# A two-layer transformer block pair: the first attention worked off in four groups of four heads

## The diff under test

The two batches' heads are taken in four groups of four heads (8 steps each). The maxima of a group run beside the exponentials of the group before it, two score tiles to a step, and its maxima are split, transposed and copied when the group begins, through one bank of the accumulator memory (bank 7) that stacks, maxima and outputs share in turn. The second batch's stacks are built by GpSimd and transposed in the steps (STACK_STEP). GpSimd's first eight weight units are held back by three waits on the splits. The scores use 96 rows instead of 128, and the memory behind them is no longer cleared. The bias of the first projection is loaded on ScalarE's queue. The second batch's way out (transposition, four products) stands between the first gate products.

```diff
-STACK_ON_VECTOR = 1
-OT_ON_VECTOR = (2, 3, 4, 5)
+STACKS_ON_VECTOR = (1, 9, 11, 13, 15)
+STACK_STEP = {(0, 1): 8, (0, 3): 9, (1, 0): 10, (1, 2): 11, (2, 1): 12, (2, 3): 13, (3, 0): 14, (3, 2): 15}
+GROUPS = 4
...
-            sp.dma_start(b_qkv[:], bqkv.partition_broadcast(P)).then_inc(got["bqkv"], 16)
-            sp.dma_start(xT0[:, :, N:], xT[1]).then_inc(got_xT[TB], 16)
+            for i in range(2):
+                cols = slice(i * 256, (i + 1) * 256)
+                sp.dma_start(xT0[:, :, N + i * 256:N + (i + 1) * 256], xT[1][:, :, cols]).then_inc(got_xT[TB + i], 16)
+            sp.dma_start(ident16[:], eye16).then_inc(got["eye"], 16)
             sp.dma_start(ident[:], eye).then_inc(got["eye"], 16)
-            sp.dma_start(ident16[:], eye16).then_inc(got["eye"], 16)
...
-            step(ms(o_norm[:, :, HD0 + 1:], 0.0))
-            for a in (QT[0], KT[0], QT[1]):
-                step(ms(a[STACK:P, :, :].bitcast(F32), 0.0))
-            ms(KT[1][STACK:P, :, :].bitcast(F32), 0.0).then_inc(pool_init, 1)
+            ms(o_norm[:, :, HD0 + 1:], 0.0).then_inc(pool_init, 1)
...
-            step(nc.gpsimd.tensor_tensor(rest[:], rest[:], part[:, 1], ALU.subtract))
-            nc.gpsimd.tensor_copy(part[:, 2], rest[:]).then_inc(pool_parts, 1)
+            step(nc.gpsimd.tensor_tensor(part[:, 2], rest[:], part[:, 1], ALU.subtract))
+            for a in range(PARTS):
+                ins = nc.gpsimd.tensor_copy(place(Qst[1][:, :, :, 0:ROWS], a, 0), spread(a, 0))
+            ins.then_inc(pool_stack, 1)
+            pool.wait_ge(pe_T, 7)
+            for a in range(PARTS):
+                ins = nc.gpsimd.tensor_copy(place(Kst[:, :, :, 0:ROWS], a, 1), spread(a, 1))
+            ins.then_inc(pool_stack, 1)
...
+                if u in (0, 3, 6):
+
+                    pool.wait_ge(dve_mparts, u // 3 + 1)
...
+            def transpose_max(group, i):
+                b, g = divmod(group, 2)
+                if i == 0:
+                    pe.wait_ge(dve_mparts, group + 1)
+                    if group == 0:
+                        pe.wait_ge(*stack_read(5))
+                    elif group == 3:
+                        pe.wait_ge(act_oT, 1)
+                    else:
+                        pe.wait_ge(*stack_read(4 * group + 7))
+                else:
+                    pe.wait_ge(act_W, 2 * group + 1)
                 for hh in range(2):
                     for t in range(TB):
                         c = hh * N + t * P
-                        mm = nc.tensor.transpose(bank16((6, 0)[b] + i % 2)[64:STACK, c:c + P],
-                                                 Qst[b][:, t, 2 * i + hh, 64:STACK], ident16[:])
+                        mm = nc.tensor.transpose(bank16(7)[64:STACK, c:c + P],
+                                                 Qst[b][:, t, 4 * g + 2 * i + hh, 64:STACK], ident16[:])
                 mm.then_inc(pe_W, 1)
...
+                if n == 0:
+                    for k in range(2, 8):
+                        pe.wait_ge(*stack_read(k))
+                if i % 2 == 0 and half == 0:
+                    pe.wait_ge(act_W, u + i // 2 + 1)
...
+                    if g == 0:
+                        pe.wait_ge(act_W, 6)
+                    else:
+                        pe.wait_ge(dve_on, 1)
...
+                    pe.wait_ge(dve_max, 64)
                 if t in (2, 3):
-                    pe.wait_ge(dve_xl, t - 1)
+                    pe.wait_ge(dve_z, t - 1)
+                if t == 7:
+                    pe.wait_ge(dve_xl, 4)
...
+                if n < TB:
+                    pe.wait_ge(*((act_W, 8), (dve_z, 3), (dve_z, 4), (dve_xl, 1))[n])
...
-            for t in range(TILES):
+            for t in range(6):
                 project0(t)
-            for i in range(4):
-                transpose_stack(0, i // 2, i % 2)
-            for i in range(H0 * TB):
-                scores_for_max(0, range(i, i + 1))
-                if i < 6:
-                    transpose_stack(0, i + 2, 0)
-                    transpose_stack(0, i + 2, 1)
-                if i >= 16:
-                    transpose_stack(1, (i - 16) // 2, i % 2)
-            scores_for_max(1, range(4))
-            for i in range(4):
-                transpose_max(0, i)
-                scores_for_max(1, range(4 + 2 * i, 6 + 2 * i))
-
-            for u in range(4):
-                for i in range(4):
-                    scores_transposed(u, i)
-                    n = 12 + 2 * (4 * u + i)
-                    scores_for_max(1, range(n, min(n + 2, 32)))
-                    if u:
-                        weigh_values(u - 1, i)
-                    if u == 3:
-                        transpose_max(1, i)
-
-            for u in range(4, 8):
-                for i in range(4):
-                    scores_transposed(u, i)
-                    weigh_values(u - 1, i)
-                    if (u, i) == (5, 0):
-                        output_to_tokens(0)
-                    if (u, i) == (5, 2):
-                        output_to_features(0)
-                    if (u, i) == (5, 3):
-                        output_product(0)
-                        output_product(1)
-                    if (u, i) == (7, 0):
-                        transpose_x(0, 0, 0)
-                        transpose_x(0, 1, 1)
-                    if (u, i) == (7, 2):
-                        output_product(2)
-                        output_product(3)
+            transpose_stack(0)
+            transpose_stack(1)
+            project0(6)
+            scores_for_max(0, range(2))
+            project0(7)
+            for m in range(2, 16):
+                scores_for_max(0, range(m, m + 1))
+                if m % 2 == 1 and m < 14:
+                    transpose_stack(2 + m // 2 - 1)
+
+            def outputs(u, i):
+
+                if (u, i) == (5, 0):
+                    output_to_tokens(0, 0)
+                if (u, i) == (5, 1):
+                    output_to_tokens(0, 1)
+                if (u, i) == (5, 3):
+                    output_to_features(0)
+                if (u, i) == (6, 1):
+                    output_product(0)
+                    output_product(1)
+                if (u, i) == (6, 3):
+                    output_product(2)
+                if (u, i) == (7, 0):
+                    output_product(3)
+                    transpose_x(0, 0, 7)
+                if (u, i) == (7, 2):
+                    transpose_x(0, 1, 0)
+                if (u, i) == (7, 3):
+                    transpose_x(0, 2, 1)
+
+            for group in range(GROUPS):
+                if group < GROUPS - 1:
+                    scores_for_max(group + 1, range(2))
+                transpose_max(group, 0)
+                if group:
+                    weigh_values(2 * group - 1, 0)
+                    weigh_values(2 * group - 1, 1)
+                for i in range(8):
+                    u = 2 * group + i // 4
+                    scores_transposed(u, i % 4)
+                    if i == 0:
+                        transpose_max(group, 1)
+                    if group < GROUPS - 1:
+                        scores_for_max(group + 1, next_maxima(i))
+                    if i < 2 and group:
+                        weigh_values(u - 1, 2 + i)
+                    if i >= 4:
+                        weigh_values(u - 1, i - 4)
+                    if (u, i % 4) in STACK_STEP:
+                        transpose_stack(STACK_STEP[u, i % 4])
+                    outputs(u, i % 4)
             for kt in range(TB):
                 weigh_values(7, kt)
-            output_to_tokens(1)
-            transpose_x(0, 2, 0)
-            transpose_x(0, 3, 1)
-            output_to_features(1)
-            for t in range(TB, TILES):
-                output_product(t)
-
-            gate_up(0, 0)
-            gate_up(0, 1)
+            transpose_x(0, 3, 7)
+            output_to_tokens(1, 0)
+            output_to_tokens(1, 1)
+
+            gate_up(0, 0, True, lambda: output_to_features(1))
+            output_product(4)
+            output_product(5)
+            gate_up(0, 1, True, lambda: output_product(6))
+            output_product(7)
             transpose_x(0, 4, 4)
             transpose_x(0, 5, 5)
             gate_up(0, 2)
...
-            stack_q(0)
+            act.dma_start(b_qkv[:], bqkv.partition_broadcast(P)).then_inc(got["bqkv"], 16)
+            stack_q0()
             for n in range(8):
-                if n != STACK_ON_VECTOR:
+                if n not in STACKS_ON_VECTOR:
                     evacuate_stack(n)
-            stack_k1()
-            stack_q(1)
-            for n in range(8, 16):
-                evacuate_stack(n)
-            for i in range(4):
-                evacuate_max0(i)
-            for u in range(4):
-                for i in range(4):
-                    exponential(u, i)
-                if 1 <= u < 3:
-                    evacuate_output(u - 1)
-            for u in range(4, 8):
-                for i in range(4):
```

(280 more changed lines are left out.)

34 lines of the change are left out of this document (13 added, 21 removed).

## The program it belongs to

```python
def _L0_attn_ref(x, Wqk_w, Wqk_b, Wv_w, Wv_b, Wo_w, Wo_b):
    qk = (x @ Wqk_w.T + Wqk_b).reshape(b, n, H, E, 2)      # H = 8, E = 8
    q, k = ...
    v = (x @ Wv_w.T + Wv_b).reshape(b, n, H, E)
    scores = einsum('bhqd,bhkd->bhqk', q, k)
    attn = softmax(scores, axis=-1) / HEAD_DIM ** 0.5
    out = einsum('bhsl,bhlv->bhsv', attn, v)
    return out @ Wo_w.T + Wo_b
x = layernorm(x + _L0_attn_ref(x, ...))
x = layernorm(x + _L0_ffn_ref(x, ...))      # silu(x @ w1.T) * (x @ w3.T) @ w2.T
x = layernorm(x + _L1_attn_ref(x, ...))
x = layernorm(x + _L1_ffn_ref(x, ...))
```

## Baseline

| | us |
|---|---|
| median of 3 runs | 588.12 (587.13 to 591.35) |
| the profiled execution, its own time | 588.17 |
| its span in the trace | 586.1 |
| TensorE busy | 549.0 (94%) |
| VectorE / ScalarE / GpSimd busy | 316.6 / 211.0 / 338.2 |

### Its profile

The page is one execution under the profiler, slowest core; times in us unless marked ns, Lnnn a source line. Parts: engine busy times, 40 slices in busy tenths (PEclk is TensorE's granted clock), DMA queues, the critical chain, the costliest instruction groups (busy, mean ns, idle before and its releaser), DMA issues.

```text
span 586.1 us, 9313 instructions
## 1 busy us (share of the span) xinstructions
PE 549.0 (94%) x3700; PEld 428.5 (73%) x3700; DVE 316.6 (54%) x474; ACT 211.0 (36%) x338; POOL 338.2 (58%) x326
## 2 busy tenths in 40 slices
PE   7877999999999999999999997999995889999996
PEld 5643454688888888888888885888884678888884
DVE  1899726572445454321004678888996355444066
ACT  0774776232222222220000105777887243333000
POOL 8694001105978757657589685456565249977611
PEclk9997999999999999999999998999998999999999
DMA  8332000002554441211113222422231003322112
GB/s 246 145 88 54 1 3 1 1 2 93 178 177 126 163 160 54 55 55 54 48 61 103 59 91 66 98 55 58 55 82 32 0 20 108 90 73 72 55 54 89
DMA packets 24459, 44.28 MB, mean 76 GB/s; under 512 B 2656, under 2 KB 5088, under 8 KB 24416
## 3 DMA queue, kind: packets, MB, share of 16 engines
q1 hardware_dynamic: 19904, 34.63, 20.4%
q10 hardware_dynamic: 4512, 9.04, 4.6%
HBM read 37.38 MB, written 2.10 MB: 67 GB/s over the span
## 4 chain that ended last, share of the span: by engine, by line
PE 64%; issue 13%; POOL 11%; DVE 5%; ACT 4%; DMA 1%; SPq 0%; POOLq 0%; DVEq 0%
PE banks L504 20%; PE banks L506 19%; PE banks L508 14%; PE banks L597 3%; DVE smax L1123 3%; PE banks L582 2%; POOL z L380 2%; POOL ring L493 2%; POOL vs L387 2%; POOL cT L378 2%; POOL rstd L362 1%; POOL ring L489 1%; PE banks L520 1%; PE banks L632 1%; DMA b_qkv<-bqkv 1%
## 5 line engine op out<-in xcount | busy, mean ns | idle before, releaser
L504 PE MATMUL banks<-xh,ring 128*128 128x512 f32 x400 | 158.1, 395 | 3.7 <-issue 3.7
L506 PE MATMUL banks<-xl,ring 128*128 128x512 f32 x400 | 157.1, 393 | 1.8 <-issue 1.8
L493 POOL TENSOR_TENSOR ring<-raw,ring 128x512 fp32r<-128x512 f32 x75 | 99.6, 1328 | 5.9
L504 PEld LDWEIGHTS banks<-xh,ring 128*128 128x128 f32 x400 | 75.9, 190 | 21.9 <-issue 6.1
L506 PEld LDWEIGHTS banks<-xl,ring 128*128 128x128 f32 x400 | 75.9, 190 | 16.0 <-issue 0.2
L508 PE MATMUL banks<-xh,ring 128*128 128x512 f32 x224 | 87.2, 389 | 0.0
L362 POOL TENSOR_TENSOR rstd<-mv,half 128x1 f32<-128x1 f32 x32 | 19.3, 605 | 103.2 <-DVE mv L1204 102.3
L489 POOL TENSOR_TENSOR ring<-raw,uscale 128x512 fp32r<-128x512 f32 x42 | 45.0, 1071 | 56.9 <-PE banks L508 51.3
L504 PE MATMUL banks<-ring,hid 128*128 128x512 f32 x184 | 71.8, 390 | 0.0
L508 PE MATMUL banks<-ring,hid 128*128 128x512 f32 x184 | 71.6, 389 | 0.0
L948 ACT CAST hid<-hf 128x512 fp32r<-128x512 f32 x46 | 28.5, 620 | 107.9 <-DVE hf L1228 71.1
(11 more groups left out here) (138 smaller groups left out, 917.6 us busy)
## 6 DMA issues: line engine op xcount, KB each, us to landing
raw<-units SPq DMA_DIRECT2D x87, 256.0 KB, 2.6
scan<-units ACTq DMA_DIRECT2D x8, 1024.0 KB, 5.6
kbd<-kT SPq DMA_DIRECT2D x32, 128.0 KB, 2.3
x_tok<-x SPq DMA_DIRECT2D x1, 2048.0 KB, 10.7
out<-x_tok SPq DMA_DIRECT2D x8, 256.0 KB, 2.0
xT<-xT SPq DMA_DIRECT2D x4, 256.0 KB, 5.3
xT<-xT SPq DMA_DIRECT2D x1, 1024.0 KB, 8.8
bias<-b SPq DMA_DIRECT2D x1, 768.0 KB, 3.9
```

What stands on the lines that cost most here:

```text
L493: nc.gpsimd.tensor_tensor(lo, w, hi.bitcast(F32), ALU.subtract).then_inc(w_ready, 1)
L504: nc.tensor.matmul(psum, sh, mh, start=first, stop=False)
L506: mm = nc.tensor.matmul(psum, sh, ml, start=False, stop=last and sl is None)
```

## A guess before measuring

VectorE's maxima bound the start, TensorE the steps once exponentials run. Gate products 6 us earlier, about 4.3 given back, about 1 us perhaps surviving; the sum was put at 2 to 6 us less, likeliest 4: 584 us, range 577 to 589.5.

## On the chip

Change in run time: -0.38%.

The changed kernel takes 587.86 us (median of 20 runs, 584.3 to 589.68) against 589.8 us for the kernel before (586.35 to 593.53): ratio 0.9962, 95% interval 0.9944 to 0.9981, so 0.4% faster, about 2 us (1.9 between the medians, 2.2 by the ratio). The profiled execution took 588.82 us, span 587.0 us, while that of before (588.17 us) was one of its quicker ones; the two traces must therefore be compared stage by stage, not by their spans.

What follows compares the result with a forecast made beforehand.

Steps and rivals of the forecast that it cites:

- the second batch's output products between the gate products cost only themselves: Between the gate products: the four output products (3.70 us) and their transposition give back about 4.3 of 6 us.
- about 4.3: Microseconds given back between the gate products by the four output products and their transposition, out of 6 us gained.
- this hold-up: At the third gate product: the second batch's normalisation holds it up, in the slower ending of about 594 us.
- a slow hand-over: Between groups, on the single shared bank: 4 us or more each time, ending slower, about 594 us; slower by over 1% 0.13.
- the sum is likeliest about 4 us: Whole kernel: 2 to 6 us less, likeliest about 4, so 584 us.
- The 1 us: After the last exponential at 100.91 us: about 1 us of the rest of the start may survive in less waiting.
- the first exponential comes much earlier and almost nothing of it reaches the last one: Start of the exponentials: the first at about 35 us instead of near 53, but TensorE's work is only moved.
- 62 us of TensorE's work and 7 to 8 us of idling: From first exponential to first gate product: TensorE's counted pieces, plus four groups' serial beginnings and the tail as idling.
- The gate products were forecast for 105 us: Start of the gate products: at about 105 us instead of 111.4, some 6 us earlier.
- the start gains 3 us because the bias is no longer waited for: Start of the kernel: the first group's constants and transposes come some 3 us earlier, the bias having landed at 10.57 us.
- each group's hand-over through the one shared bank: Beginning of each of four groups: split, transposition, ScalarE copy of about 1 us and first scores idle TensorE some 1.5 us.

## Looking back

### Why the prediction was right in size up to the gate products and wrong behind them

The measured outcome is 0.4% faster (ratio 0.9962, interval 0.9944 to 0.9981), about 2 us; the prediction said 584 us, 4.1 us less than the 588.12 us given, in a range that holds the measured 587.86.

**The main cause.** The work in groups gains 3 us, and the second batch's way out, moved between the gate products, loses half of that again. From VectorE's first row maximum to ScalarE's last exponential the kernel before took 79.36 and 79.58 us in two traces (81.79 in a third, whose granted clock was 0.75 from 30 to 40 us where the other two had 1.00), the changed one 77.14 and 76.42. From the last exponential to the second gate product 10.59 us became 5.69, 4.9 gained; but from there to the fourth SiLU (ScalarE's activation of the fourth chunk, by which both kernels have done the same work) 20.87 us became 27.28, 6.4 lost. Of these 6.4 us 4.0 are the second batch's transposition and output products, now standing between the gate products, and 2.4 us are new waits of TensorE for VectorE. The run that settles it moved two hidden products (on VectorE, the activated gate times the up products) forward in VectorE's order, the first ahead of the second batch's layer norms and the second in among them, and left TensorE's order alone: the stretch fell to 24.84 us and the kernel took 585.14 instead of 587.02 us. With the output products put back in front of the gate products the stretch was 20.88 us again, and the kernel took 584.86 us. So that half of the change, as it was made, brings nothing, and what the kernel gains comes from the work of the groups, ahead of the last exponential: with the output products put back that way still took 76.45 us. How much of it belongs to the fewer maxima ahead of the first exponential, to GpSimd's held-back units or to the rest of that half, no run separates.

**That the second batch's output products between the gate products cost only themselves: wrong, and this is the step that failed.** The prediction gave back "about 4.3" of 6 us by which the gate products come earlier; it was 6.4. The work measured 4.0 us, but the waits of 2.4 us were missing from the sum. It had named this hold-up, but only as the way to a slower end and together with a slow hand-over, instead of pricing it. It could have been read before: VectorE's list has the pair of layer norms ahead of the first hidden product, which frees the accumulator bank that TensorE's next products need, and a pair takes 5 us (112.05 to 117.1 in the changed kernel). In the kernel before, the pair began at 108.89 us, 2.6 us ahead of the second gate product, and VectorE then stood idle for 3.02 us before the hidden product at 117.02. In the changed kernel the pair began 6.8 us behind the second gate product, and the hidden product had to wait for it.

**That the sum is likeliest about 4 us: its own terms don't give that.** 6 us earlier, less 4.3 given back, plus 1 for less waiting after the last exponential make 2.7; no term stands behind the rest. The 1 us did not come: with the output products back in front, the second gate product came 0.85 us later after the last exponential than in the kernel before. That 2.7 lies near the measured 2 is luck, since from the first maximum to the gate products 7 to 8 us were gained and 6.4 given back.

**That the first exponential comes much earlier and almost nothing of it reaches the last one: right.** It came at 37.3 us (35 forecast) instead of 54.95 (put near 53), but the last only 1.3 us earlier. TensorE's work between them grew by 12.1 us, since 46 score products instead of 22 and all 64 transpositions of the second batch's stacks now fall there, and its idling by 3.1 us over a stretch 15.25 us longer. From the first exponential to the first gate product the prediction counted 62 us of TensorE's work and 7 to 8 us of idling; of the 67.63 us measured TensorE was busy for 62.43 and idle for 5.2. The gate products were forecast for 105 us and came at 104.95 in that trace, a hit that its late start helped: they came at 100.4 to 103.1 in three other traces with the same order behind the last exponential.

**That the start gains 3 us because the bias is no longer waited for: not shown.** The first maximum came at 20.33 to 23.34 us in three traces of the kernel before and at 18.66 to 22.45 in four with the changed start; the means are 21.74 and 20.95, 0.8 us apart in a scatter of 3 to 4, although one of the eight projections (1.46 us of TensorE) no longer stands ahead of it. With the loads in the old order and everything else as in the changed kernel it took 586.39 against 587.02 us. The bias is off the path, but the first input tile then lands after 5.5 to 6.6 us instead of 4.0 to 4.1.

**That each group's hand-over through the one shared bank leaves TensorE some 1.5 us idle, or 4 us in the bad case: it cost less in all but the first group.** TensorE waited 1.9 us in the first group (0.71 for the split, 1.18 for ScalarE's copy), 0.23 us in the second and in the third, and 1.0 us in the fourth (0.77 and 0.23). The split of the maxima itself became cheap. Before, with GpSimd busy beside it, the five steps on 32 elements per partition took 4.6 us from 41.83 us on, and one subtraction 0.93 us, against 0.21 us at 69.92 us with GpSimd idle (VectorE's timeline before):

```profile
42.17 0.93 DVE L1135 TENSOR_TENSOR srest<-smax,Qst 128x32 f32<-128x32 f32 x1
...
69.92 0.21 DVE L1135 TENSOR_TENSOR srest<-smax,Qst 128x32 f32<-128x32 f32 x1
```

After, with 16 elements and GpSimd's weight units held back until each split was done, all four steps of the second split took 0.94 us (50.35 to 51.28). The Trainium skill, GPSIMD Engine Reference, section Specifications, says that GpSimd's access to the on-chip memory is shared with VectorE and contends with VectorE instructions that have two inputs there; the 0.93 against 0.21 us agree.

**The size of the gain.** Start 0.8 us, and first maximum to fourth SiLU 111.7 us on average in three traces before against 109.7 in two after: 2.8 us together. Behind the fourth SiLU the two traces of the changed kernel took 454.46 and 454.25 us, the three of before 453.53 to 453.73, which takes 0.7 us off again; why is not shown. The 2.1 us left stand against 2.2 us (20 runs, by the ratio) and 3.5 us (590.52 against 587.02, one chip) timed. The first pair of traces showed no gain at all, 132.37 and 132.54 us at the fourth SiLU, because that of the changed kernel had a late start (first maximum at 22.45 us). How much of the average belongs to a clock that fell at other places stays open: without the trace of before that had 0.75 at 30 to 40 us it would be 110.9 us.

### What to carry to other kernels

When work is moved between the products of a bound engine, follow its consumers into the other engines' lists: what stands behind them there frees the banks that the next products need. Work that comes later on one engine costs no more than itself only if the list of the next engine is put in the new order too. And earlier work on an engine that is the bound further on is worth only the idling it removes, not the microseconds by which it comes earlier.

### What was not expected of the hardware

The changed kernel started its first maximum at 18.66 us in one execution and at 22.45 in another. TensorE's first projections (six tiles, 48 matmuls) show both parts of it, in these two executions and in that with the hidden products moved, which has the same instructions up to there (start, duration, line, operation, [idle before, what ended it]):

```profile
6.41 8.04 PE L528 MATMUL banks<-w_qkv,xT 128*128 128x192 f32 x48 [0.87 <-DMA xT<-xT]
```
```profile
7.28 10.96 PE L528 MATMUL banks<-w_qkv,xT 128*128 128x192 f32 x48 [1.74 <-DMA xT<-xT]
```
```profile
7.39 9.72 PE L528 MATMUL banks<-w_qkv,xT 128*128 128x192 f32 x48 [2.02 <-DMA xT<-xT]
```

The first tile lands up to 1 us apart, and the same 48 matmuls take 8.04, 10.96 or 9.72 us. In the last of the three the granted clock stood at 0.85 from 5 to 10 us and at 0.81 from 10 to 15; in the slowest the profile gives 1.00 there, so what slowed it stays open. A difference of 0.4% between two single traces of this kernel is smaller than this scatter; only intervals inside a trace, such as the 27.26 and 27.28 us between gate and SiLU, repeat to a few hundredths.
